# Moving the input norm's second half behind the mask, and TensorE's input transposes behind the values

### What does this kernel compute?

```python
h = h + _L0_attn_ref(_layernorm(h, axis=-1), W_qkv, W_proj, b_proj, temperature)
h = h + _L0_ffn_ref(_layernorm(h, axis=-1), route_id, Wi, bi, Wr, br, Ws, bs, Wo, bo)

# attention: 8 heads of 8, N = 141 tokens, a mask of locality on an 11 x 11 grid
attn = jnp.einsum('bhqd,bhkd->bhqk', q, k) * (scale * temperature[0])
attn = jnp.where(mask[None, None, :, :], attn, -jnp.inf)
attn = jax.nn.softmax(attn, axis=-1)
out = jnp.einsum('bhqk,bhkd->bhqd', attn, v)

# layer norm
(x - m) / jnp.sqrt(v + eps)
```

### Which lines change?

VectorE's input norm is cut in two: `norm1_centre` (sum, mean, difference) stays at the end of the step of b = 2, and `norm1_squares` (square, sum of squares) goes behind the mask of the next step, b = 0. `norm1_end` goes from before the row maximum to behind it. GpSimd's `power` for the input goes from the end of b = 2 to the start of b = 0. TensorE takes `front1`, the input's transposes, behind `values` and `back_y` in place of ahead of them, and ScalarE copies yT ahead of xT. No instruction is added or removed.

```diff
@@ -1668,12 +1668,12 @@
                     back_out(*old[0:2])
                 if c := at(i, p, b, -1):
                     scores(*c)
-                if b == 0 and nxt:
-                    front1(*nxt[0:2])
                 if c := at(i, p, b, 1):
                     values(*c)
                 if b == 0 and old:
                     back_y(*old[0:2])
+                if b == 0 and nxt:
+                    front1(*nxt[0:2])
                 if b == 0 and nxt:
                     front2(*nxt[0:2])
                 if b == 0 and old:
@@ -1754,10 +1754,10 @@
                 nxt = here and at(i, p, 0, -3)
                 if c := at(i, p, b, 1):
                     pT_copy(*c)
+                if b == 0 and old:
+                    yT_copy(*old[0:2])
                 if b == 0 and nxt:
                     xT_copy(*nxt[0:2])
-                if b == 0 and old:
-                    yT_copy(*old[0:2])
                 if b == 1 and prev:
                     oT_copy(*prev[0:2])
                 if b == 1 and old:
@@ -1793,6 +1793,11 @@
 
             def norm(x, n, sq, st, mu, va, chain, base, va_ready, g, free):
 
+                norm_centre(x, n, st, mu, chain, base, g, free)
+                norm_squares(n, sq, va, chain, base, va_ready, g)
+
+            def norm_centre(x, n, st, mu, chain, base, g, free):
+
                 wide = [128, 3, 64]
                 nc.vector.tensor_reduce(st[:], x[:], axis=AX.X, op=ALU.add).then_inc(chain, 1)
                 dve.wait_ge(chain, base + 4 * g + 1)
@@ -1800,6 +1805,9 @@
                 dve.wait_ge(chain, base + 4 * g + 2)
                 free()
                 nc.vector.tensor_tensor(n[:], x[:], mu[:].unsqueeze(2).to_broadcast(wide), ALU.subtract).then_inc(chain, 1)
+
+            def norm_squares(n, sq, va, chain, base, va_ready, g):
+
                 dve.wait_ge(chain, base + 4 * g + 3)
                 nc.vector.tensor_tensor(sq[:], n[:], n[:], ALU.mult).then_inc(chain, 1)
                 dve.wait_ge(chain, base + 4 * g + 4)
@@ -1809,12 +1817,14 @@
                 dve.wait_ge(rs_ready, 2 * g + 2)
                 nc.vector.tensor_tensor(n[:], n[:], rs[:].unsqueeze(2).to_broadcast([128, 3, 64]), ALU.mult).then_inc(n_ready, 1)
 
-            def norm1(i, p):
+            def norm1_centre(i, p):
                 g = num(i, p)
                 dve.wait_ge(xs_in[p], 32 * (i + 1))
 
-                norm(xs[p], xn, xsq, st1, mu1, va1, c1, 1, va1_ready, g,
-                     lambda: at_least(dve, xT_psr, g))
+                norm_centre(xs[p], xn, st1, mu1, c1, 1, g, lambda: at_least(dve, xT_psr, g))
+
+            def norm1_squares(i, p):
+                norm_squares(xn, xsq, va1, c1, 1, va1_ready, num(i, p))
 
             def norm1_end(i, p):
                 norm_end(xn, rs1, rs1_ready, xn_ready, num(i, p))
@@ -1876,9 +1886,10 @@
                 nc.vector.tensor_tensor(fin[p][:], ff_ps[:, 0:192].rearrange("p (b d) -> p b d", b=3), h1b[p][:], ALU.add
                                         ).then_inc(fin_ready, 1)
 
-            norm1(0, 0)
+            norm1_centre(0, 0)
+            norm1_squares(0, 0)
             norm1_end(0, 0)
-            norm1(0, 1)
+            norm1_centre(0, 1)
 
             dve.wait_ge(t_experts, 16 * len(expert_loads))
             nc.vector.tensor_tensor(ws[:, :, 0:HID], ws[:, :, 0:HID], ident[:].unsqueeze(1).to_broadcast([128, 2, HID]), ALU.add
@@ -1890,12 +1901,14 @@
                 nxt, nxt2 = here and at(i, p, 0, -3), here and at(i, p, 0, -6)
                 if here:
                     with_mask(i, p, b)
+                if b == 0 and nxt:
+                    norm1_squares(*nxt[0:2])
                 if b == 0 and old:
                     norm_end(yn, rs2, rs2_ready, yn_ready, num(old[0], old[1]))
+                if here:
+                    row_max(i, p, b)
                 if b == 0 and nxt:
                     norm1_end(*nxt[0:2])
-                if here:
-                    row_max(i, p, b)
                 if b == 0 and (c := at(i, p, 0, 9)):
                     final(*c[0:2])
                 if b == 0 and prev:
@@ -1905,7 +1918,7 @@
                 if b == 2 and prev:
                     residual(*prev[0:2])
                 if b == 2 and nxt2:
-                    norm1(*nxt2[0:2])
+                    norm1_centre(*nxt2[0:2])
             each_step(dve, step, 3, 3)
 
         @block.gpsimd
@@ -1943,23 +1956,22 @@
                 nc.gpsimd.tensor_tensor(h1b[p][:], h1[p][:], bo[:].unsqueeze(1).to_broadcast([128, 3, 64]), ALU.add
                                         ).then_inc(h1b_ready, 1)
 
-            for p in range(2):
-                power(va1, rs1, va1_ready, rs1_ready, 0, p)
+            power(va1, rs1, va1_ready, rs1_ready, 0, 0)
             keys(0, 0, 0)
             keys(0, 0, 1)
             pool.wait_ge(t_experts, 16 * len(expert_loads))
 
             def step(i, p, b):
                 here, prev = at(i, p, 0, 0), at(i, p, 0, 3)
-                nxt, nxt2 = here and at(i, p, 0, -3), here and at(i, p, 0, -6)
+                nxt = here and at(i, p, 0, -3)
+                if b == 0 and nxt:
+                    power(va1, rs1, va1_ready, rs1_ready, *nxt[0:2])
                 if here:
                     shift(i, p, b)
                 if b < 2 and nxt:
                     keys(nxt[0], nxt[1], b)
                 if b == 2 and prev:
                     power(va2, rs2, va2_ready, rs2_ready, *prev[0:2])
-                if b == 2 and nxt2:
-                    power(va1, rs1, va1_ready, rs1_ready, *nxt2[0:2])
                 if b == 2 and prev:
                     with_bias(*prev[0:2])
             each_step(pool, step, 2, 3)
```

### What did one profiled run look like?

How to read it: one execution, slowest core, us unless ns; L and a number is a source line. 1 busy time by engine, 2 the same in 40 slices (tenths; PEclk the granted TensorE clock), 3 DMA queues, 4 the chain that set the end, 5 groups by cost and what they waited for, 6 DMA issues and landing times. The chain is left out here.

```text
span 3556.3 us, 202068 instructions
## 1 busy us (share of the span) xinstructions
PE 3112.2 (88%) x86496; PEld 2138.2 (60%) x86496; DVE 2435.7 (68%) x3756; ACT 2234.4 (63%) x3645; POOL 2122.4 (60%) x1147
## 2 busy tenths in 40 slices
PE   6877786999987999968999968999999996999998
PEld 3555565777765777756777753333333333777776
DVE  6655546888866888857888854444444444899996
ACT  3544454777755777755777735777777773565554
POOL 2223315999956999947999944444444443666664
PEclk8888887999988999988999978999999997999998
DMA  2232234555544555544555541211121111000000
GB/s 82 97 90 81 89 115 135 178 176 172 180 157 131 177 178 174 171 153 135 179 176 176 177 145 54 56 54 56 53 56 53 56 44 39 14 13 12 13 13 9
DMA packets 206411, 366.15 MB, mean 103 GB/s; under 512 B 107186, under 2 KB 124146, under 8 KB 206018
## 3 DMA queue, kind: packets, MB, share of 16 engines
q1 hardware_dynamic: 194610, 350.25, 31.9%
q10 hardware_dynamic: 7920, 10.03, 0.9%
q0 software_dynamic: 3744, 3.84, 0.7%
HBM read 206.31 MB, written 157.71 MB: 102 GB/s over the span
## 5 line engine op out<-in xcount | busy, mean ns | idle before, releaser
L1302 POOL TENSOR_TENSOR rstd<-var,mhalf 128x16 f32<-128x16 f32 x512 | 1530.1, 3003 | 737.1 <-DVE var L1079 731.6
L571 PEld LDWEIGHTS ps<-d,hp 128*32 128x32 f32 x32768 | 414.2, 113 | 281.1 <-issue 122.9
L571 PE MATMUL ps<-d,hp 128*32 128x48 f32 x32768 | 496.5, 212 | 91.1 <-issue 49.4
L1093 DVE TENSOR_TENSOR zt<-ps,rstd 128x512 f32<-128x512 f32 x512 | 351.8, 687 | 231.3 <-POOL rstd L1302 226.8
L1079 DVE TENSOR_REDUCE var<-sq 128x16 f32<-128x528 f32 x384 | 403.4, 1051 | 89.0 <-ACT sq L777 88.2
L817 ACT COPY asb<-ps 128x384 f32<-128x384 f32 x512 | 254.4, 497 | 316.9 <-PE ps L571 197.4
L777 ACT ACTIVATE sq<-ps 128x512 f32<-128x512 f32 x512 | 288.6, 597 | 164.9 <-PE ps L496 121.2
L546 PE MATMUL ps<-ident,hp 128*128 128x128 f32 x2048 | 377.9, 309 | 10.9 <-ACT ho L801 8.4
L496 PEld LDWEIGHTS ps<-cwl,hc 64*64 64x64 f32 x16384 | 271.4, 138 | 138.3 <-issue 132.1
L507 PEld LDWEIGHTS ps<-dyi,gt 64*48 64x48 f32 x16384 | 232.4, 125 | 182.1 <-issue 170.1
L479 PE MATMUL ps<-zb,ex 48*128 48x512 f32 x1024 | 301.8, 665 | 41.0 <-DVE zb L1139 30.8
(11 more groups left out here) (171 smaller groups left out, 4814.2 us busy)
## 6 DMA issues: line engine op xcount, KB each, us to landing
h_scratch<-ho SPq DMA_DIRECT2D x256, 512.0 KB
hc<-h_scratch SPq DMA_DIRECT2D x256, 512.0 KB, 4.3
wsb<-in_w SPq DMA_DIRECT2D x64, 288.0 KB
gin<-g_scratch SPq DMA_DIRECT2D x252, 72.0 KB
gin<-g_scratch SPq DMA_DIRECT2D x504, 36.0 KB
g_scratch<-hp SPq DMA_DIRECT2D x32, 192.0 KB, 3.9
g_scratch<-hp ACTq DMA_DIRECT2D x32, 192.0 KB, 4.2
tokens<-wsb SPq DMA_DIRECT2D x256, 4.0 KB
```

The costliest lines, as they stand in the source:

```text
L571: last = nc.tensor.matmul(a_ps[row:row + 32, 2 * TRIG * k:2 * TRIG * k + 2 * TRIG], hp[b][:, u, 8 * j + k].rearrange("p v r -> p (v r)"), ...
L1093: nc.vector.tensor_tensor(by_px(zt[h][:, u]), by_px(main_ps(s, h, u)), scale, ALU.mult).then_inc(norm_ready, 1)
L1302: nc.gpsimd.tensor_tensor(rstd[u][:], var[u][:], mhalf[:], ALU.pow).then_inc(rstd_ready, 1)
```

### How fast was the old version?

| what | value |
|---|---|
| time, median of 3 runs | 3552.66 us (3552.12 to 3556.34) |
| profiled execution, its own time | 3558.11 us |
| its span | 3556.3 us |
| PE busy in 3100 to 3400 us of the span | 289.35 us |
| DVE busy there | 272.54 us |
| POOL busy there | 188.60 us |
| ACT busy there | 178.43 us |
| granted TensorE clock there | 1.00 of full speed |
| starts of h (the residual addition, one per pair) | 3204.09, 3220.79, 3237.77, 3254.46, 3271.45, 3288.14 us |

### What was predicted before the run?

TensorE's order was taken to set the end (busy 289 of 300 us), VectorE close behind (273). An average 0.22 us by 32 pairs, about 7 us slower, gave 3560 us, range 3546 to 3578.

### What happened to the run time?

Change in run time: +0.23%.

The changed kernel took 3562.94 us in the median (3551.23 to 3578.85, 39 runs), the kernel before 3554.72 us beside it (3544.36 to 3565.92, 39 runs). The ratio is 1.0023, with a 95% interval of 1.0015 to 1.0032: about 8 us slower.

A forecast was written before the change was run, and what follows sets the result against it.

The forecast's parts named there:

- The sum behind it: Loop of 32 image pairs in the last 540 us: on average 0.22 us longer per pair, about 7 us in all.
- TensorE would idle about 0.55 us for the copy of xT: TensorE between the input's transposes and wk's matmul: idle for the copy (0.39 us) and its hand-overs, about 0.55 us.
- the short pairs of the loop would grow by about 0.4 us and the others by about 0.1: Loop periods of 16.70 and 16.98 us: short ones grow about 0.4 us, others about 0.1, also saving a mask wait.
- the 0.3 us taken off the wait for waits that the change removes: TensorE in a short pair: the exponential's wait (0.19 us) and small gaps, 0.3 us, subtracted from the new wait.
- the row maximum would come about 0.4 us earlier: VectorE in the loop: the maximum waits behind square and sum, not the input's scaling (0.74 us); about 0.4 us earlier.
- xn would be ready about 1 us later: VectorE in the loop: xn's scaling moves behind the maximum, so xn is ready about 1 us later.
- The rival that xn's scaling would be held up by GpSimd's subtraction: Slow side, in the loop: scaling beside GpSimd's subtraction costs up to 1.4 us a pair, near 3595 us; no separate chance.

### Why was the prediction right in its number, and what it had wrong?

**The number: right by luck.** The prediction was 3560 us, 0.2% slower; the kernel took 3562.94 us, ratio 1.0023 (1.0015 to 1.0032). The sum behind it, 0.22 us for each of 32 pairs at full clock, is not what the traces show: 16 pairs of the loop took 269.48 us before and 269.47 us after, and the runs put the 8 us down to the clock, which the sum does not contain. Nor do its terms add up as stated: an idle time of 0.55 us less 0.3 us leaves 0.25 us for a short pair, not 0.4, and 0.4 and 0.1 average to 0.25, not 0.22.

**The main cause of the slowdown is TensorE's clock.** The change makes TensorE wait 0.53 to 0.63 us for the copy of xT ahead of the wk matmul, and in every second pair another 0.21 us for pT some 2.5 us earlier. Behind these waits the granted clock falls at times from 2.4 to 1.2 GHz. In a second trace of the changed kernel this happened in two pairs of the loop: the wq matmuls took 1.15 us instead of 0.64, the pair's granted clock was 0.91, and it took 18.61 us instead of 16.93. Over the runs the mean granted clock was 0.9337, against 0.9369 for the kernel before on the same chip, and the medians differ by 10.1 us. The 0.0032 between them is an estimated 11 us of 3555 us if TensorE sets the pace wherever the clock is low, and 7 us by the 2.2 us for each 0.001 that a line through the changed kernel's own executions gives. What shows it to be the cause: with three useless transposes in the wait, and a loop that was otherwise nearly the same, the kernel took 3550.83 us, ratio 0.9994 (0.9982 to 1.0006) to the kernel before, at a mean granted clock of 0.9375. The Trainium skill, on the page "TensorE: Matmul & The Clock Gate" (Part 1), says that a monitor sets this clock by how busy TensorE has recently been. The runs agree: useless work brought the mean from 0.9337 to 0.9375 (measured on two chips, on which the kernel before had 0.9369 and 0.9366).

**That TensorE would idle about 0.55 us for the copy of xT: right.** It measured 0.53 and 0.63 us. With the experts' matmul put into that gap the loop went from 33.68 to 33.07 us per two pairs and the kernel to 3541.50 us, ratio 0.9977 (0.9964 to 0.9991).

**That the short pairs of the loop would grow by about 0.4 us and the others by about 0.1: wrong.** Pairs of two lengths alternate in the loop. They went from 16.70 to 16.76 and from 16.98 to 16.92 us, a draw. The term that failed is the 0.3 us taken off the wait for waits that the change removes. It was read from idle times in brackets, and these count from the modelled end of the matmul before. Starts give more. These are TensorE's rows of a short pair in the kernel before (timeline; the turn, that is the transposes of the probabilities, then the scores and the experts' matmul; the next turn began at 3214.41, and this pair's h, the residual addition, at 3204.09):

```profile
3208.23 1.13 PE L1587 MATMUL pst<-identt,sm 128*119 128x128 f32 x8
...
3209.51 1.03 PE L1576 MATMUL pst<-km,qT 64*64 64x476 f32 x8
...
3213.42 0.81 PE L1632 MATMUL pst<-yT,wi 128*128 128x384 f32 x2
```

From the turn to the scores it was 1.28 us and is now 1.07: the scores had been waiting for the mask in the short pairs too, 0.21 us that the prediction did not count. From the experts' matmul to the turn it was 0.99 us and is now 0.64: the wait for the exponential was worth 0.35 us, not 0.19. From the turn to the next h another 0.10 us went. That is 0.66 us. Against it, 1.02 us pass from the input's transposes to the next work instead of 0.42, and the wq matmul follows wk's 0.10 us later than it did: 0.70 us.

**That the row maximum would come about 0.4 us earlier: right in direction, too small.** It starts 5.31 us after the residual addition h instead of 6.25. Most of the rest is the mean of h: it took 0.60 us before and ended at 3205.47, as GpSimd's subtraction did (3205.45), and takes 0.20 us now that the subtraction is nearly done when it starts. Timeline of VectorE and GpSimd, two rows before and two after:

```profile
3204.87 0.60 DVE L1799 TENSOR_SCALAR mu<-st 128x3 f32<-128x3 f32 x1
3203.67 1.78 POOL L1936 TENSOR_TENSOR sm<-sm,mx 128x952 f32<-128x952 f32 x1 [1.33 <-DVE mx L1837]
...
3197.30 0.20 DVE L1804 TENSOR_SCALAR mu<-st 128x3 f32<-128x3 f32 x1
3195.70 1.78 POOL L1949 TENSOR_TENSOR sm<-sm,mx 128x952 f32<-128x952 f32 x1 [1.51 <-DVE mx L1847]
```

Nor does xn's scaling meet GpSimd's bias addition any more, and it takes 0.36 us instead of 0.74. The Trainium skill, "GPSIMD Engine Reference" (section 1, Specifications), says that VectorE and GpSimd share an interface to SBUF, with contention for some kinds of VectorE instruction, among them those with two inputs from SBUF. The traces agree for xn's scaling, which has two; of what kind the mean's instruction is, with its one tensor input, no run here shows.

**That xn would be ready about 1 us later: too large.** It was 0.53 us, for the same reason.

**The rival that xn's scaling would be held up by GpSimd's subtraction did not happen in the loop.** The scaling starts just ahead of the subtraction and takes 0.36 us on average; it is GpSimd's subtractions that take longer, 1.90 us on average instead of 1.84. Only once, at the start of the stage (2998.90 us, beside a subtraction that began at 2998.84), did the scaling take 1.93 us.

**The possibility of a fall in the clock was not in the prediction at all.** The one trace at hand had a granted clock of 1.00 in the loop, and the sum took that as given, also for a loop with other gaps. This is the term that it put at nothing.

**What stays open.** Where the extra time at the lower clock sits is not shown. The mean granted clock of an untraced run is one number for the whole span. The two traces of the changed kernel, both of short executions (3551.84 and 3553.24 us), caught none and two of the loop's pairs at the lower clock; the median's 8 to 10 us would be five or six of them at 1.68 us, and no execution with so many was traced. The clock falls outside the loop too: the first pair of the stage took 19.66 and 21.02 us in two traces of the kernel before, and 19.24 us (granted clock 0.82) and 16.41 us (1.00) in those of the changed kernel. More falls there, or at the end of the stage, could carry a part of it. Nor is it settled why the changed order needs both halves: TensorE's and ScalarE's order alone has the same wait of 0.63 us, but not the 0.21 us ahead of it, and took 3556.19 us, ratio 1.0009 (0.9999 to 1.0020), at a mean granted clock of 0.9363.

### What carries over to other kernels?

When an engine's order is changed, look for what stands between a producer and the first instruction that needs its result: here the one step that had other work in the gap (the experts' matmul ahead of wk) was faster than both kernels, while the same gap left empty was slower. A loop that keeps its length in one trace can still be slower in the median; compare the mean granted clock of many runs, look for single long iterations, and look at the first and last iterations too. And compare start to start, not bracketed idle times, when a sum is to come out to a tenth of a microsecond.

### What did the runs show of the hardware that was not expected?

TensorE's clock fell in the middle of a loop in which TensorE was busy 286 of 300 us and no wait was longer than 0.63 us; it fell in some pairs and not in others of the same schedule, and each of the two traced falls cost 1.68 us. In the first pair of the stage, behind the same wait of 1.07 us, it fell in one trace of the changed kernel and not in the other. In the kernel before, with 289 of 300 us, neither of two traces shows a fall in the loop; both show one in the first pair. Three transposes that compute nothing (0.49 us) in the wait for xT took the kernel from 1.0023 to 0.9994 of the time of the kernel before, about 10 us.
